# The tail of an on-chip softmax attention: the residual joins in PSUM, ScalarE compares two arrivals, GpSimd normalises

## The chip, the cores and the metric

One Trainium2 chip, all eight cores, one launch. Cores 2b and 2b+1 both compute batch entry b in full; only the last stage differs between them, where each makes one half of the 256 output columns. They exchange nothing. The metric is the device time in microseconds (us) of the slowest core.

## The reference, cut to what matters

```python
x = x + lightning_attention(layernorm(x))      # "layer 1"
x = x + routed_ffn(layernorm(x))               # ffn "a"
x = x + softmax_attention(layernorm(x))        # the stage whose end is changed
x = x + routed_ffn(layernorm(x))               # ffn "b"

# softmax_attention, end of it (B 4, T 1024, C 256, y has 64 columns)
y = softmax(masked q k^T / 4) @ v
return y @ Wo + bo

# routed_ffn: K = 64 of 1024 rows of each batch entry pass through the ffn
weights = x_normed @ W_r + b_r                                # one number per row
topk_vals, topk_idx = top_k(weights, 64)
selected = weights > topk_vals[:, -1]
processed = zeros.at[topk_idx].add(ffn(x_normed[topk_idx]) * gated weight)
return processed + x_normed * ~selected
```

## The kernel before, in words

Each core holds its batch entry as `x_sb`, 8 tiles of 128 rows with 256 columns and 8 spare columns for row statistics. The softmax attention is `causal_attention` (L1675). It works in two halves f of four tiles. Scores, exponentials and products with the values run in 48 steps (`NE`), and small pieces of work, the slots, are laid into these steps by `schedule()` (L1515). Each slot fills one of four PSUM banks `ps_f` in turn, and ScalarE (`BY_ACT`) or VectorE empties it. A slot is named by its kind, half and index. After step 47 the slots of the second half follow one another, and this is the tail that the change touches:

- Y(1,1) adds the parts of the value sums; VectorE divides (L1810 to L1820). U(1,0) turns y; ScalarE takes it as `yT` (L1933).
- O(1,0) and O(1,1) are y @ Wo, two tiles each (L2060). `add_output` (L1828) adds each bank to `x_sb` on VectorE. GpSimd has added the bias bo to `x_sb` long before (L1882, semaphore `bias_added`).
- `Router.statistics` (L117): for the two tiles of an arrival VectorE takes row statistics (L121), means and variances (L126), variance plus epsilon (L130), and the dot product of the centred row with W_r (L135). GpSimd takes the root (L142) and makes the routing weight of each row (L178).
- W(1,0) and W(1,1): TensorE spreads an arrival's weights over all partitions (L186), and ScalarE copies them into `weights_row` (L192).
- `Router.count` (L237): a row is selected if fewer than 64 of the 1024 weights are larger. VectorE compares a tile's weights with columns of `weights_row` and sums into `counts`.
- `compare_ahead`, `less_ahead`, `sum_ahead`, `take_sums` (L199, L206, L214, L225): for an arrival in `ahead` the comparison of its weights with the earlier arrivals is made on ScalarE (Sign, then Relu), both readings of it are used, and TensorE's product with minus ones gives the counts of the earlier tiles.
- The router of this stage has four arrivals, tiles (0,2), (1,3), (4,6), (5,7), numbered 0 to 3; only arrival 3 is in `ahead`. The first two are counted at step 39.
- The normalised rows `xn` of arrival 2 are made on ScalarE (L164 and L168), of arrival 3 on GpSimd (L150).

Each engine runs its own list in order; semaphores join them. `keep_warm` (L2105) are TensorE products whose result nobody reads, `WARM_TAIL` (L1512) says how many stand where. Then `select_ffn` "b" starts: L1318 and L1319 wait for all comparisons, L1320 adds up the counts, L1405 to L1408 number the chosen rows, L1330 makes the selection matrix, and L1420 gathers the normalised rows, for which it waits for `normed` of all arrivals (L1415), as L1335 does.

Of the kernel before, what the change touches and what calls it, by code (L numbers as in the profile page):

```python
# [62 lines left out]
class Router:  # L63
# [4 lines left out]

    def __init__(self, nc, ctx, m, tag, arrivals, ahead):
        def sb(name, shape, dt=F32):  # L70
# [4 lines left out]

        self.nc, self.m, self.arrivals, self.ahead = nc, m, arrivals, ahead
        self.starts = [sum(len(tiles) for tiles in arrivals[:a]) * P for a in range(len(arrivals) + 1)]
        self.counts = sb("counts", [P, T, len(arrivals) + len(ahead)])
# [37 lines left out]

    def statistics(self, dve, a, scraps):  # L117

        nc, x, tiles = self.nc, self.m.x, self.arrivals[a]
        for t in tiles:  # L120
            last = nc.vector.bn_stats(self.stats[:, t, :], x[:, t, 0:D])  # L121
        last.then_inc(self.stats_ready, 1)
        dve.wait_ge(self.stats_ready, a + 1)
        nc.vector.memset(self.carrier[:, :], 0.0)
        for t in tiles:
            last = nc.vector.bn_aggr(x[:, t, MEAN:MEAN + 2], self.stats[:, t, :])  # L126
        last.then_inc(self.moments_ready, 1)
        dve.wait_ge(self.moments_ready, a + 1)
        at = self.span(a)
        nc.vector.tensor_scalar(self.var_eps[:, at], x[:, at, VAR], EPS, None, ALU.add).then_inc(self.var_ready, 1)  # L130
        if a:

            dve.wait_ge(self.dots_ready, a)
        for i, t in enumerate(tiles):
            last = nc.vector.scalar_tensor_tensor(scraps[i], x[:, t, 0:D], x[:, t, MEAN:MEAN + 1], self.m.wr[:, :],  # L135
                                                  ALU.subtract, ALU.mult, accum_out=x[:, t, DOT:DOT + 1])
        last.then_inc(self.dots_ready, 1)
# [56 lines left out]
    def compare_ahead(self, act, a, row, results):  # L194

        earlier = self.starts[a]
        act.wait_ge(self.weights_ready, a + 1)
        for i, t in enumerate(self.arrivals[a]):
            self.nc.scalar.activation(results[i][:, 0:earlier], row[:, 0:earlier], ACT.Sign, bias=self.m.x[:, t, WEIGHT:WEIGHT + 1],  # L199
                                      scale=-1.0).then_inc(self.signs_ready, 1)  # L200

    def less_ahead(self, act, a, results):
        earlier = self.starts[a]
        for i in range(len(self.arrivals[a])):
# [3 lines left out]
    def sum_ahead(self, pe, a, results, bank):  # L208

        nc, n_arrived = self.nc, len(self.arrivals[a])  # L210
        pe.wait_ge(self.compared_ahead, self.tiles_ahead(a) + n_arrived)
        for n, t in enumerate(sum((list(tiles) for tiles in self.arrivals[:a]), [])):
            for i in range(n_arrived):
# [4 lines left out]
    def tiles_before(self, a):  # L218
        return [slice(0, self.arrivals[a][0])] if len(self.arrivals[a]) == 1 else [self.span(b) for b in range(a)]

# [7 lines left out]
    def count(self, dve, a, row, scraps):  # L228

        first, last = self.starts[a:a + 2]  # L230
        dve.wait_ge(self.counts_cleared, self.CLEARS)
        for t in sum((list(tiles) for tiles in self.arrivals[a if a in self.ahead else 0:a + 1]), []):
            if self.compares >= len(scraps):
# [1250 lines left out]
ST = SPAN // P  # L1484
# [26 lines left out]
WARM_X = {("X", 0, DK - 1): 4}  # L1511
WARM_TAIL = {"values": 4, ("Y", 1, 1): 3, ("U", 1, 0): 2, ("O", 1, 1): 14, ("W", 1, 0): 10, ("W", 1, 1): 16, "sums": 2}  # L1512

# [47 lines left out]


ATT_ARRIVALS = [list(range(f * ST + i, f * ST + ST, 2)) for f in range(2) for i in range(2)]

# [110 lines left out]
def causal_attention(nc, m, w, router, x_done, program, block, tag="c"):  # L1675
    with ExitStack() as ctx:
# [30 lines left out]
        weights_row, count_scraps = xnT[:, 0, :], [turned_a, turned_b]  # L1707
        ahead = [probs[:, i, :].bitcast(BF16) for i in range(2)]
        dot_scraps = [rot[:, i * D:(i + 1) * D] for i in range(2)]
# [19 lines left out]
        y_step = sem("y_step")  # L1729
        bias_added = sem("bias_added")  # L1730

        def tiles_of(f, i):
# [7 lines left out]
        def _(dve):  # L1740
# [80 lines left out]

            def add_output(f, i):

                slot = ("O", f, i)
                tiles = tiles_of(f, i)
                dve.wait_ge(bias_added, f + 1)
                dve.wait_ge(ring_filled, SLOT_NO[slot] + 1)
# [18 lines left out]
            for m in range(-1, NE + 1):  # L1846
                for kind, a, b in SCHEDULE[m]:
# [14 lines left out]
                    if kind == "Y":  # L1862
                        normalise(a, b)
                    if kind == "O":
                        add_output(a, b)
                        dve.wait_ge(ring_dve, taken_before((kind, a, b), False) + 1)
                        router.statistics(dve, 2 * a + b, dot_scraps)
                if m == COUNTED_AT:
# [8 lines left out]
        def _(pool):  # L1877
# [31 lines left out]
            for i in range(2, 4):  # L1909
                router.root(pool, i)  # L1910
                router.weigh(pool, i)
                if i == 2:
                    router.negate_root(pool, i)
            router.normalise(pool, nc.gpsimd, 3)

        @block.scalar
        def _(act):
            def take(slot):
# [13 lines left out]
                if kind == "U":  # L1932
                    nc.scalar.activation(yT[:, 2 * a:2 * a + 2, :].rearrange("p t c -> p (t c)"), src[:, 0:2 * P], ACT.Copy)\  # L1933
                        .then_inc(ring_act, 1)

            def high(f):
# [23 lines left out]
            for m in range(-1, NE + 1):  # L1960
# [3 lines left out]
                for slot in SCHEDULE[m]:  # L1964
                    if slot == ("X", 1, DK - 1):
                        high(0)
                    if slot[0] in BY_ACT:
                        take(slot)
                    if slot == ("W", 1, 0):
                        router.normalise_on_act(act, 2, 0)  # L1970
                if m == SECOND_HIGH_AT:
# [3 lines left out]

            act.wait_ge(ring_act, taken_before(("W", 1, 0), True) + 1)
            router.compare_ahead(act, 3, weights_row, ahead)
            router.less_ahead(act, 3, ahead)
            router.take_sums(act, 3, ps_y[0])

        @block.tensor
        def _(pe):
# [14 lines left out]
            def fill(slot):  # L1997
# [57 lines left out]
                if kind == "O":  # L2055
# [3 lines left out]
                    for n in range(2):  # L2059
                        last = nc.tensor.matmul(dst[:, n * D:(n + 1) * D], yT[up:up + CKV, 2 * a + n, :], w.wo[up:up + CKV, :],  # L2060
                                                start=True, stop=True)
                if kind == "W":
                    last = router.spread(pe, 2 * a + b, dst)
                last.then_inc(ring_filled, 1)

            def exp_piece(m):
# [41 lines left out]
            for m in range(-1, NE + 1):  # L2108
                if m == NE:
                    for n in range(NE - LAG, NE):  # L2110
                        value_piece(n)
                    keep_warm(WARM_TAIL["values"])
                for slot in SCHEDULE[m]:
                    fill(slot)
                    if m == NE:
                        keep_warm(WARM_TAIL.get(slot, 0))
# [3 lines left out]
                if LAG <= m < NE:  # L2120
                    value_piece(m - LAG)
            router.sum_ahead(pe, 3, ahead, ps_y[0])
            keep_warm(WARM_TAIL["sums"])

# [42 lines left out]
def build(nc, io, out):  # L2167
    with ExitStack() as program:
        m = Shared(nc, program)
        places = Places(nc, program)  # L2170
        router_a = Router(nc, program, m, "a", L1_ARRIVALS, L1_AHEAD)
        router_b = Router(nc, program, m, "b", ATT_ARRIVALS, (len(ATT_ARRIVALS) - 1,))
        block = program.enter_context(nc.Block())
# [44 lines left out]
```

## Time and profile before

| | |
|---|---|
| time of three runs, median | 378.27 us (378.22 to 379.53) |
| the profiled execution, its own time | 376.11 us |
| its span on the slowest core (core 0) | 374.4 us |
| spans of the other cores | 373.6 to 374.0 us |
| busy share over the span: PE, DVE, ACT, POOL | 96%, 73%, 60%, 55% |
| granted TensorE clock, mean of each core | 0.997 to 1.000 |

The span runs from the first to the last instruction of one execution. PE is TensorE, DVE VectorE, ACT ScalarE, POOL GpSimd. PE's share holds the `keep_warm` products too. Times in rows are counted from the start of the span. In the timeline two instructions of one group that overlap are merged: "x2" is their count, and the second number is from the start of the first to the end of the last.

### The profile page before, as it was taken

The page shows a single profiled execution, that of the slowest core. Times are in us where ns is not written, and L with a number is a line of the kernel's source. Part 1 is how long each engine was busy: PE and PEld are TensorE (multiplying, and loading weights), DVE is VectorE, ACT ScalarE, POOL GpSimd, SP SyncE. Part 2 cuts the span into 40 slices and gives each one's busy share as a digit, 9 for nine tenths or more (in the row PEclk, how much of TensorE's full clock was granted, in tenths as well). Part 3 has the DMA queues.
Part 4 walks back from the last instruction along what each step waited for, and adds up shares of the span by engine and source line. Part 5 has one row for each costly group of instructions (what it writes and reads, how often), then busy time and mean ns, then how long its engine had stood idle before and what let it go on. Part 6 is the DMA issues. An engine that isn't in the chain of part 4 may idle for free.

```text
span 374.4 us, 6495 instructions; the slowest of 8 cores (373.6 to 374.4 us)
## 1 busy us (share of the span) xinstructions
PE 361.2 (96%) x2169; PEld 276.5 (74%) x2169; DVE 272.0 (73%) x659; ACT 222.9 (60%) x485; POOL 207.6 (55%) x213
## 2 busy tenths in 40 slices
PE   7999999999999999999999999998999999989996
PEld 7886877778778868878777677777666777666675
DVE  3796797678768578679668888776756857871963
ACT  1797757376656466656475573634247597882443
POOL 3367576556765465566566776772157668750600
PEclk9999999999999999999999999999999999999999
DMA  7970102017020010000000000073000000000001
GB/s 184 287 253 4 56 3 70 2 18 250 20 70 2 0 58 0 2 2 0 2 0 2 1 1 3 1 202 109 0 0 3 0 3 0 0 2 0 3 0 58
DMA packets 9382, 15.59 MB, mean 42 GB/s; under 512 B 2563, under 2 KB 6276, under 8 KB 9222
## 3 DMA queue, kind: packets, MB, share of 16 engines
q1 hardware_dynamic: 8806, 14.92, 13.4%
q8 instruction: 18, 0.29, 0.3%
q10 hardware_dynamic: 544, 0.26, 0.2%
q14 instruction: 14, 0.11, 0.1%
HBM read 14.65 MB, written 0.52 MB: 41 GB/s over the span
## 4 chain that ended last, share of the span: by engine, by line
PE 76%; DVE 12%; ACT 5%; issue 3%; DMA 1%; POOL 1%; SPq 0%; DVEq 0%; POOLq 0%; ACTq 0%
PE proj L998 16%; PE ps_w L1109 12%; PE ps_o L1070 7%; PE ps_s L1049 7%; PE ps_o L1064 7%; PE ps_u L1083 5%; PE ps_y_c L2098 3%; DVE part_max_c L1793 2%; PE ps_b_c L2075 2%; PE ps_f_c L2013 2%; DVE qT L588 1%; ACT probs_hi_c L1949 1%; DMA x_sb<-in_x 1%; PE ps_f_c L2034 1%; ACT probs_c L1947 1%
## 5 line engine op out<-in xcount | busy, mean ns | idle before, releaser
L916 POOL TENSOR_TENSOR swapped<-swapped,sin_sb 128x512 f32<-128x512 f32 x40 | 53.2, 1335 | 36.8 <-ACT swapped L792 36.8
L940 POOL TENSOR_TENSOR v_dec_lo<-v_dec,v_dec_hi 128x512 fp32r<-128x512 f32 x28 | 36.2, 1294 | 37.4 <-ACT v_dec_hi L827 37.1
L998 PE MATMUL proj<-xnT_hi,wkq_hi 128*128 128x512 f32 x74 | 43.2, 584 | 0.1
L930 POOL TENSOR_TENSOR q_dec<-qT,outer_sb 128x512 f32<-128x512 f32 x28 | 40.9, 1462 | 4.1 <-DVE qT L588 2.5
L1906 POOL TENSOR_TENSOR probs_lo_c<-probs_c,probs_hi_c 128x512 fp32r<-128x512 f32 (+3 forms) x34 | 33.0, 995 | 9.5 <-ACT probs_hi_c L1949 9.2
L791 ACT ACTIVATE swapped<-proj 64x512 f32<-64x512 f32 x37 | 22.0, 595 | 25.8 <-PE proj L998 25.7
L836 ACT ACTIVATE oT_hi<-ps_o 128x512 fp32r<-128x512 f32 x28 | 16.6, 594 | 32.2 <-PE ps_o L1070 32.2
L816 ACT ACTIVATE v_dec<-v_rows,vdecay_sb 128x128 f32<-128x128 f32 x112 | 35.6, 389 | 0.3
L588 DVE TENSOR_TENSOR qT<-qT,swapped 128x512 f32<-128x512 f32 x32 | 32.5, 1036 | 1.5 <-POOL swapped L916 1.4
L1049 PE MATMUL ps_s<-qT,kT 128*128 128x512 f32 x64 | 33.3, 602 | 0.3 <-DVE qT L588 0.2
L630 DVE TENSOR_TENSOR oT_lo<-ps_o,oT_hi 128x512 fp32r<-128x512 f32 x28 | 19.3, 689 | 18.9 <-ACT oT_hi L836 18.8
L1070 PE MATMUL ps_o<-scores,v_rows 128*128 128x512 f32 x64 | 32.8, 594 | 0.0
L1109 PE MATMUL ps_w<-wo_hi,oT_hi 128*128 128x256 f32 x112 | 32.3, 289 | 0.0
L1109 PE MATMUL ps_w<-wo_hi,oT_lo 128*128 128x256 f32 x112 | 31.4, 280 | 0.0
L1109 PE MATMUL ps_w<-wo_lo,oT_hi 128*128 128x256 f32 x112 | 31.3, 280 | 0.0
L1064 PE MATMUL ps_o<-q_dec,state 128*128 128x128 f32 x224 | 30.0, 277 | 0.9 <-issue 0.9
L1947 ACT ACTIVATE probs_c<-ps_b_c 128x512 f32<-128x512 f32 (+3 forms) x48 | 24.8, 518 | 10.0 <-PE ps_b_c L2077 6.4
L1793 DVE TENSOR_REDUCE part_max_c<-ps_f_c 128x1 f32<-128x512 f32 (+3 forms) x48 | 23.9, 549 | 8.6 <-PE ps_f_c L2034 5.1
L998 PE MATMUL proj<-xnT_lo,wkq_hi 128*128 128x512 f32 x74 | 29.3, 396 | 0.0
L998 PE MATMUL proj<-xnT_hi,wkq_lo 128*128 128x512 f32 x74 | 29.2, 395 | 0.0
L1064 PEld LDWEIGHTS ps_o<-q_dec,state 128*128 128x128 f32 x224 | 27.4, 191 | 1.9 <-issue 1.6
L610 DVE TENSOR_TENSOR qT<-proj,cos_sb 128x512 f32<-128x512 f32 x29 | 19.8, 682 | 8.6 <-ACT swapped L792 8.6
(326 smaller groups left out, 965.6 us busy)
## 6 DMA issues: line engine op xcount, KB each, us to landing
raw_wo<-in_wo SPq DMA_DIRECT2D x4, 512.0 KB, 3.8
w<-in_w SPq DMA_DIRECT2D x2, 1024.0 KB
raw_kq<-in_wkq SPq DMA_DIRECT2D x3, 640.0 KB, 3.8
x_sb<-in_x SPq DMA_DIRECT2D x4, 256.0 KB, 5.8
rope_c<-in_a_rope SPq DMA_DIRECT2D x1, 1024.0 KB, 7.1
decay_sb<-in_decay SPq DMA_DIRECT2D x1, 768.0 KB, 10.9
outer_sb<-in_outer SPq DMA_DIRECT2D x1, 768.0 KB, 10.0
sel_in_c<-in_a_sel SPq DMA_DIRECT2D x1, 768.0 KB, 6.8
```

The costliest lines, as they stand in the source:

```text
L588: nc.vector.tensor_tensor(dst, dst, swapped[:, r % NSWAP, :], ALU.add).then_inc(roped, 1)
L816: last = nc.scalar.activation(v_dec[:, n % 2, j * DH:(j + 1) * DH], v_rows[:, f, g % 2, i, :], ACT.Copy, scale=vdecay[:, h:h + 1])
L916: nc.gpsimd.tensor_tensor(swapped[:, r % NSWAP, :], swapped[:, r % NSWAP, :], sin[:, f * HALF:(f + 1) * HALF], ALU.mult)\
L930: nc.gpsimd.tensor_tensor(q_dec[:, s % 2, :, :], qT[:, f, :, i * P:(i + 1) * P], outer[:, g * GROUP:(g + 1) * GROUP, :], ALU.mult).then_in ...
L940: nc.gpsimd.tensor_tensor(v_dec_lo[:, n % 2, :], v_dec[:, n % 2, :], v_dec_hi[:, n % 2, :].bitcast(F32), ALU.subtract)\
L998: last = nc.tensor.matmul(dst, lhs(k, a), rhs(k, b), start=i == 0, stop=i == len(PRODUCTS) - 1)
L1049: nc.tensor.matmul(ps_s[s % 2][:, :], kT[:, f, i * P:(i + 1) * P], qT[:, f, :, i * P:(i + 1) * P], start=True, stop=True).then_inc(scores_ ...
L1064: nc.tensor.matmul(ps_o[s % 2][:, j * P:(j + 1) * P], state[:, j, :], q_dec[:, s % 2, j, :], start=j == 0, stop=False)
L1070: nc.tensor.matmul(ps_o[s % 2][:, :], v_rows[:, f, g % 2, i, :], scores[:, s % 2, :], start=c == 0, stop=True)\
L1109: last = nc.tensor.matmul(out_bank(s)[:, c % 2 * D:(c % 2 + 1) * D], o[:, s % 2, j * P:(j + 1) * P], w, start=j == 0 and i == 0, stop=j == ...
L1793: nc.vector.tensor_reduce(w.part_max[:, h, i, s0 // SPAN:s0 // SPAN + 1], ps_f[SLOT_NO[slot] % NBANKS][:, 0:s1 - s0], AX.X, ALU.max).then_ ...
L1906: nc.gpsimd.tensor_tensor(probs_lo[:, m % RING, 0:n1 - n0], probs[:, m % RING, 0:n1 - n0], probs_hi[:, m % RING, 0:n1 - n0].bitcast(F32), ...
```

## The change

`Router` gets `covered`: for an arrival in `ahead`, up to which arrival ScalarE compares. Arrivals 2 and 3 are now both in `ahead`, and both are compared there with the first half only (512 columns); between themselves they are compared on VectorE. For the second half, x is no longer added on VectorE: TensorE multiplies it by the identity into the O bank ahead of y @ Wo, statistics and dot products read the bank, and ScalarE copies the sum to `x_sb` after them. GpSimd normalises both arrivals. The `keep_warm` products of the tail are placed anew, 36 in place of 51.

```diff
 class Router:
+        self.covered = {a: covered.get(a, a) for a in ahead}
...
-    def statistics(self, dve, a, scraps):
+    def statistics(self, dve, a, scraps, rows=None):
-        for t in tiles:
-            last = nc.vector.bn_stats(self.stats[:, t, :], x[:, t, 0:D])
+        rows = rows or [x[:, t, 0:D] for t in tiles]
+        for i, t in enumerate(tiles):
+            last = nc.vector.bn_stats(self.stats[:, t, :], rows[i])
...
-            last = nc.vector.scalar_tensor_tensor(scraps[i], x[:, t, 0:D], x[:, t, MEAN:MEAN + 1], self.m.wr[:, :],
+            last = nc.vector.scalar_tensor_tensor(scraps[i], rows[i], x[:, t, MEAN:MEAN + 1], self.m.wr[:, :],
...
     def compare_ahead / less_ahead:
-        earlier = self.starts[a]
+        earlier = self.starts[self.covered[a]]
     def sum_ahead:
-        for n, t in enumerate(sum((list(tiles) for tiles in self.arrivals[:a]), [])):
+        for n, t in enumerate(sum((list(tiles) for tiles in self.arrivals[:self.covered[a]]), [])):
     def count:
-        for t in sum((list(tiles) for tiles in self.arrivals[a if a in self.ahead else 0:a + 1]), []):
+        for t in sum((list(tiles) for tiles in self.arrivals[self.covered.get(a, 0):a + 1]), []):
...
-WARM_TAIL = {"values": 4, ("Y", 1, 1): 3, ("U", 1, 0): 2, ("O", 1, 1): 14, ("W", 1, 0): 10, ("W", 1, 1): 16, "sums": 2}
+WARM_TAIL = {("U", 1, 0): 2, ("O", 1, 1): 11, ("W", 1, 0): 8, ("W", 1, 1): 3, ("sums", 0): 10, ("sums", 1): 2}
+ATT_AHEAD = (2, 3)
...
-        ahead = [probs[:, i, :].bitcast(BF16) for i in range(2)]
+        ahead = {a: [probs[:, 2 * n + i, :].bitcast(BF16) for i in range(2)] for n, a in enumerate(ATT_AHEAD)}
...
         @block.vector
-                    if kind == "O":
-                        add_output(a, b)
+                    if kind == "O" and a == 0:
+                        add_output(b)
                         dve.wait_ge(ring_dve, taken_before((kind, a, b), False) + 1)
-                        router.statistics(dve, 2 * a + b, dot_scraps)
+                        router.statistics(dve, b, dot_scraps)
+                    if kind == "O" and a == 1:
+                        slot = (kind, a, b)
+                        dve.wait_ge(ring_filled, SLOT_NO[slot] + 1)
+                        router.statistics(dve, 2 + b, dot_scraps, [ps_f[SLOT_NO[slot] % NBANKS][:, n * D:(n + 1) * D] for n in range(2)])
...
         @block.gpsimd
             for i in range(2, 4):
                 router.root(pool, i)
                 router.weigh(pool, i)
-                if i == 2:
-                    router.negate_root(pool, i)
-            router.normalise(pool, nc.gpsimd, 3)
+            for i in range(2, 4):
+                pool.wait_ge(x_taken, i - 1)
+                router.normalise(pool, nc.gpsimd, i)
...
         @block.scalar
+            def take_x(i):
+                slot, tiles = ("O", 1, i), tiles_of(1, i)
+                act.wait_ge(router.dots_ready, 3 + i)
+                nc.scalar.activation(x_sb[:, tiles, 0:D], ps_f[SLOT_NO[slot] % NBANKS][:, :].rearrange("p (t d) -> p t d", d=D), ACT.Copy)\
+                  .then_inc(x_taken, 1)
...
+                    if slot == ("W", 1, 0):
+                        take_x(0)
                     if slot[0] in BY_ACT:
                         take(slot)
                     if slot == ("W", 1, 0):
-                        router.normalise_on_act(act, 2, 0)
+                        router.compare_ahead(act, 2, weights_row, ahead[2])
+                        router.less_ahead(act, 2, ahead[2])
...
-            act.wait_ge(ring_act, taken_before(("W", 1, 0), True) + 1)
-            router.compare_ahead(act, 3, weights_row, ahead)
-            router.less_ahead(act, 3, ahead)
-            router.take_sums(act, 3, ps_y[0])
+            take_x(1)
+            router.compare_ahead(act, 3, weights_row, ahead[3])
+            router.less_ahead(act, 3, ahead[3])
+            for n, a in enumerate(ATT_AHEAD):
+                router.take_sums(act, a, ps_y[n])
...
         @block.tensor
                     for n in range(2):
                         last = nc.tensor.matmul(dst[:, n * D:(n + 1) * D], yT[up:up + CKV, 2 * a + n, :], w.wo[up:up + CKV, :],
-                                                start=True, stop=True)
+                                                start=a == 0, stop=a == 0 or n == 1)
...
+            def add_x(i):
+                dst = bank_of(("O", 1, i))
+                pe.wait_ge(bias_added, 2)
+                for n in range(2):
+                    nc.tensor.matmul(dst[:, n * D:(n + 1) * D], ident[:, :], x_sb[:, ST + i + 2 * n, 0:D], start=n == 0, stop=False)
...
                         value_piece(n)
-                    keep_warm(WARM_TAIL["values"])
+                    add_x(0)
                 for slot in SCHEDULE[m]:
                     fill(slot)
+                    if slot == ("Y", 1, 1):
+                        add_x(1)
...
-            router.sum_ahead(pe, 3, ahead, ps_y[0])
-            keep_warm(WARM_TAIL["sums"])
+            for n, a in enumerate(ATT_AHEAD):
+                router.sum_ahead(pe, a, ahead[a], ps_y[n])
+                keep_warm(WARM_TAIL["sums", n])
...
-        router_b = Router(nc, program, m, "b", ATT_ARRIVALS, (len(ATT_ARRIVALS) - 1,))
+        router_b = Router(nc, program, m, "b", ATT_ARRIVALS, ATT_AHEAD, {ATT_AHEAD[1]: 2})
```

## Rows read from the trace of the kernel before

**Rows 1.** The chain of work that ended last: start us, length us, what.

```profile
346.81 0.70 DVE x_sb L1828
...
360.26 3.71 PE bank_b L1420 x32
```

**Rows 2.** VectorE's timeline, 344 to 359 us: start us, us, engine line op, out<-in, count.

```profile
344.13 0.36 DVE L1818 TENSOR_TENSOR y_c<-ps_f_c,y_scale_c 128x64 f32<-128x64 f32 x2
...
347.53 0.75 DVE L121 BATCH_NORM_STATS2 row_stats_b<-x_sb 128x6 f32<-128x256 f32 x2
...
349.50 0.68 DVE L1828 TENSOR_TENSOR x_sb<-x_sb,ps_f_c 128x512 f32<-128x512 f32 x1
...
352.17 0.47 DVE L237 TENSOR_SCALAR_CACHE_REDUCE turned_a_c<-xnT_c,x_sb 128x256 f32<-128x256 f32 x1
...
353.77 1.01 DVE L237 TENSOR_SCALAR_CACHE_REDUCE turned_a_c<-xnT_c,x_sb 128x768 f32<-128x768 f32 x1
...
355.64 1.28 DVE L237 TENSOR_SCALAR_CACHE_REDUCE turned_a_c<-xnT_c,x_sb 128x1024 f32<-128x1024 f32 x1
...
358.04 0.09 DVE L237 DVE_READ_ACCUMULATOR turned_b_c<-xnT_c,x_sb 128x1 f32 x1
```

**Rows 3.** GpSimd's timeline, 348 to 356 us, same columns.

```profile
348.85 0.86 POOL L142 TENSOR_TENSOR x_sb<-row_var_eps_b,minus_half 128x2 f32<-128x2 f32 x1 [16.24 <-DVE row_var_eps_b L130]
349.82 0.66 POOL L178 TENSOR_SCALAR x_sb<-x_sb,br 128x1 f32<-128x1 f32 x2
...
353.15 2.44 POOL L150 TENSOR_SCALAR xn<-x_sb 128x256 f32<-128x256 f32 x2
```

**Rows 4.** TensorE's timeline, 343 to 358 us, same columns.

```profile
343.68 0.95 PE L2105 MATMUL ps_b_c<-sel_c 128*128 128x512 f32 x3
...
350.62 0.40 PE L186 MATMUL ps_f_c<-ident,x_sb 128*128 128x128 f32 x2 [0.48 <-POOL x_sb L178]
350.78 2.55 PE L2105 MATMUL ps_b_c<-sel_c 128*128 128x512 f32 x10
...
357.32 0.45 PE L214 MATMUL ps_y_c<-minus_one_b,probs_c 128*128 128x1 bf16 x12
```

**Rows 5.** ScalarE's timeline, 351 to 358 us, same columns.

```profile
351.06 0.38 ACT L192 ACTIVATE xnT_c<-ps_f_c 128x256 f32<-128x256 f32 x1 [5.60 <-PE ps_f_c L186]
...
353.77 0.38 ACT L192 ACTIVATE xnT_c<-ps_f_c 128x256 f32<-128x256 f32 x1 [0.58 <-PE ps_f_c L186]
354.05 1.75 ACT L199 ACTIVATE probs_c<-xnT_c,x_sb 128x768 bf16<-128x768 f32 x2
355.70 1.56 ACT L206 ACTIVATE probs_c<-probs_c 128x768 bf16<-128x768 bf16 x2
357.81 0.30 ACT L225 ACTIVATE counts_b<-ps_y_c 128x2 f32<-128x2 f32 x3 [0.55 <-PE ps_y_c L214]
```

**Rows 6.** Groups by line and shape, TensorE: count, busy us, mean ns, idle before.

```profile
L1109 PE MATMUL ps_w<-raw_wo,sin_sb 128*128 128x256 f32 x24 | 5.8, 383 | 0.0
```

**Rows 7.** Groups by line and shape, VectorE, reads of SBUF and of PSUM.

```profile
L135 DVE SCALAR_TENSOR_TENSOR rot_c<-x_sb,wr 128x256 f32<-128x256 f32 x8 | 3.5, 478 | 0.0
...
L1347 DVE SCALAR_TENSOR_TENSOR vals_lo<-bank_a,xg_weight,vals_hi 128x256 fp32r<-128x256 f32 x1 | 0.5, 484 | 2.0 <-ACT vals_hi L1387 2.0
```

**Rows 8.** Groups by line and shape, ScalarE.

```profile
L1924 ACT ACTIVATE xnT_c<-ps_f_c 128x512 f32<-128x512 f32 x4 | 2.3, 591 | 10.6 <-PE ps_f_c L2004 10.6
...
L199 ACT ACTIVATE probs_c<-xnT_c,x_sb 128x768 bf16<-128x768 f32 x2 | 1.8, 926 | 0.0
L206 ACT ACTIVATE probs_c<-probs_c 128x768 bf16<-128x768 bf16 x2 | 1.6, 830 | 0.0
...
L199 ACT ACTIVATE v_dec<-raw_kq,x_sb 128x640 bf16<-128x640 f32 x1 | 0.8, 819 | 0.0
...
L206 ACT ACTIVATE v_dec<-v_dec 128x640 bf16<-128x640 bf16 x1 | 0.7, 736 | 0.0
```

**Rows 9.** Page part 2: granted TensorE clock in 40 slices, 9 is full.

```profile
PEclk9999999999999999999999999999999999999999
```

More of the change, by code:

```diff
@@ L63, with __init__ @@
 class Router:
-    def __init__(self, nc, ctx, m, tag, arrivals, ahead):
+    def __init__(self, nc, ctx, m, tag, arrivals, ahead, covered={}):
         def sb(name, shape, dt=F32):
@@ L202, in less_ahead @@
     def less_ahead(self, act, a, results):
-        earlier = self.starts[a]
+        earlier = self.starts[self.covered[a]]
         for i in range(len(self.arrivals[a])):
@@ L218, in tiles_before @@
     def tiles_before(self, a):
-        return [slice(0, self.arrivals[a][0])] if len(self.arrivals[a]) == 1 else [self.span(b) for b in range(a)]
+        return [slice(0, self.arrivals[a][0])] if len(self.arrivals[a]) == 1 else [self.span(b) for b in range(self.covered[a])]
     def take_sums(self, act, a, bank):
@@ L1730, in causal_attention @@
         bias_added = sem("bias_added")
+        x_taken = sem("x_taken")
         def tiles_of(f, i):
@@ L1820, in normalise, with add_output @@
                 last.then_inc(ring_dve, 1)
[L1822 to L1826, printed above, removed]
+            def add_output(i):
+                slot = ("O", 0, i)
+                tiles = tiles_of(0, i)
+                dve.wait_ge(bias_added, 1)
                 dve.wait_ge(ring_filled, SLOT_NO[slot] + 1)
```

## The prediction, made before the changed kernel had run

> **What bounds the kernel now.** I read the chain of waits first, then the timelines of the four engines over the tail. After the last products with the values, the chain goes through the O products and then stays on VectorE from 346.81 (first add of the output) until the counts are complete, with no other engine in it; 2 us later TensorE gathers the chosen rows at 360.26 [rows 1]. VectorE has hardly a gap in these 11.3 us: add, statistics, add, statistics, counts [rows 2]. ScalarE waits 5.60 us for the first spread weights and then ends its comparison in step with VectorE: its last copy of sums ends at 357.81 + 0.30 = 358.11 [rows 5], VectorE's last reading at 358.04 + 0.09 = 358.13 [rows 2]. So two chains end together, and what counts is how far the later of them moves. A wait of engine on engine is about 0.1 us in these rows.
>
> **The parts.** Times are on core 0's clock of the profiled execution.
>
> *Identity products.* Each of the two `add_x` is two fp32 products of 256 columns with 128 rows, which the trace writes as four records. The nearest row, fp32 products of that size, has 24 records in 5.8 us, 0.24 each [rows 6]: 0.97 us for four. Bounds: that, since nothing of this shape went faster, and 4 x 0.383 = 1.53 with no overlap. The first stands where four keep-warm products stood, 1.02 us at 0.255: nothing changes. The second stands where three stood, from 343.68 to 344.63 [rows 4]; it would end at 344.65, while U waits for y, complete at 344.13 + 0.36 = 344.49 [rows 2]. I take 0.05 us of delay, 0 to 0.6.
>
> *The adds.* Two `add_output` leave VectorE, from 346.81 to 347.53 and from 349.50 on for another 0.7 [rows 1, 2]. That is -1.4 us on VectorE.
>
> *Statistics from PSUM.* No row has BATCH_NORM_STATS2 reading PSUM. For the dot product there are near rows: 478 ns with SBUF, 484 ns with a PSUM operand of the same shape [rows 7]. I take 0 for all eight instructions, between 0 and 8 x 0.006 = 0.05 us by these rows. A block of statistics is 349.50 - 347.53 = 1.97 us long [rows 2].
>
> The Trainium skill, page "VectorE: DVE Perf Modes", section on the TRN2 errata, gives 58 cycles plus the elements for an SBUF source and 120 plus the elements for a PSUM source. By that rule eight instructions would cost 8 x 62 / 0.96 GHz = 0.52 us more. Rows 7 differ by 6 ns where the rule has 65, so I go by the rows; the rule's outcome is a rival below.
>
> *First arrival of the second half (2).* Statistics run from 346.86. The root starts 348.85 - 347.53 = 1.32 after them, the weights 0.97 after the root, ending 0.66 later [rows 2, 3], and the spread follows 0.14 later [rows 4], ScalarE's copy 0.44 after that [rows 5]. So: root 348.18, weights 349.15 to 349.81, spread 349.95, copy 350.39 to 350.77. ScalarE's new copy of x, 128x512, takes 0.59 [rows 8], from 348.95 (dot products done) to 349.54: it lies in ScalarE's idle time and delays nothing. VectorE is through both statistics at 346.86 + 2 x 1.97 = 350.80 and starts to count at 350.85.
>
> *Comparisons on ScalarE.* Sign takes 926 ns for 768 columns and 819 for 640, 0.84 ns a column; Relu 830 and 736, 0.73 a column [rows 8]. In pairs the second starts 0.825 (Sign, two starts in 355.70 - 354.05) and 0.73 (Relu, 1.56 - 0.83) after the first [rows 5]. Cut to 512 columns: 0.61 and 0.54. The four of arrival 2 run from 350.67 to 350.67 + 2 x 0.61 + 0.54 + 0.64 = 353.07. The two-pass normalising that stood here goes.
>
> *Second arrival (3).* Its statistics start at 348.83, so the root starts at 350.15 (GpSimd is free since 349.81), weights until 351.78, spread possible at 351.92. TensorE has eight keep-warm products from 350.11, until 352.15, so the spread is 0.2 late; its bank is full at 352.59. ScalarE is in the Relus until about 352.94: *this is the new wait.* Behind it the row copy runs 352.94 to 353.32, and VectorE waits for it. Next on ScalarE, in this order: copy of x (0.5, to about 353.75), Signs and Relus of arrival 3, ending 353.72 + 1.22 + 0.54 + 0.64 = 356.1, then the sums.
>
> *Counts on VectorE.* Arrival 2 against itself and all before: now only tiles 4 and 6, 2 x 0.935 = 1.87 (355.64 - 353.77), in place of 1.87 plus four of 0.40 [rows 2]. From 350.85 to 352.72. Then the wait until 353.41, 0.69 us. Then two of 0.40 (tiles 4, 6 against arrival 3, new) and two of 1.20 (358.04 - 355.64): until 353.41 + 3.2 + 0.09 = 356.70. VectorE's own sum is -1.4 (adds) -1.6 (four counts) +0.8 (two counts) = -2.2, of which the wait takes 0.7 back and the late U 0.05.
>
> *Sums.* TensorE's sum for arrival 2 fits in between; with its ten keep-warm products (2.55, [rows 4]) it is busy until about 355.9, under the 356.1 at which ScalarE's last Relu ends. The sum for arrival 3 has 8 products in place of 12; first product to ScalarE's copy was 357.81 - 357.32 = 0.49 [rows 4, 5], I take 0.42. ScalarE's copies of the last sums then end at 356.16 + 0.42 + 0.24 = 356.82. That is later than VectorE's 356.70 and sets the end; it was 358.13. Gain: 1.3 us.
>
> *GpSimd.* It loses the small negation and gets two tiles more: four of 1.22 (2.44 for two, [rows 3]), 4.9 us from 351.8; the second pair waits for ScalarE's second copy (353.75) and doesn't feel it. End 356.7. Who needs it is the gather, at 360.26 - 1.3 = 358.96: covered by 2.2 us. Each tile may cost up to 1.78 before it shows.
>
> After the counts nothing changes but a longer first reduction (48 for 40 elements). No DMA is moved; the SP queue isn't touched.
>
> Sum: 376.11 - 1.3 = 374.8 for an execution like the profiled one. The median of the runs is 2.2 us above that; the change sits inside the span, so I take the same difference from it: 378.27 - 1.3 = 377.0.
>
> **Rivals.**
>
> *PSUM reads are dearer* by 0.065 each. Four instructions lie ahead of the weights of arrival 2 and all eight ahead of the counts, so both chains slip by up to 0.52: gain 0.8, 377.5. For it: the statistics instruction itself has no PSUM row. Against: [rows 7].
>
> *ScalarE is quicker than scaled.* The end is ScalarE's chain: two row copies, two x copies, four Signs, four Relus. If the pairs of 512 columns overlap more, 0.1 us for each of eight, it ends 0.8 earlier, the wait of VectorE goes too, and the gain is 2.1: 376.2. Against: two sizes in the trace lie on one line.
>
> *GpSimd becomes the bound.* Four normalisings beside VectorE's counts. At 2.5 us a tile they would end at 361.8, 1.6 us behind the old start of the gather: 379.9. It is slower than before from 2.1 us a tile. Against: the same instruction ran at 1.22 beside the same counts [rows 3].
>
> *The slower side: TensorE's clock.* It was granted in full, 2.4 GHz, in all 40 slices [rows 9]; the tail now has 36 keep-warm products, not 51. If an emptier stretch drops it to 1.2 GHz and it is still there at the gather, the gather's 3.71 us [rows 1] double: +3.7 - 1.3 = +2.4, 380.7. It decides when TensorE idles longer than it did: 0.48 us ahead of the first spread [rows 4]. By my times the gaps are 0.4 (349.5 to 349.95), under 0.1 and 0.2, so I don't expect it.
>
> **How the numbers follow.** Forecast 0.70; dearer PSUM reads 0.10; quicker ScalarE 0.12; GpSimd 0.03; clock 0.05. The forecast's own bounds: 0.6 us less gain if the second identity product isn't hidden, 0.5 more if the pairs pack tighter, and about 0.5 us either way for medians of three runs (they spanned 1.3 us): 376.0 to 378.1. With the neighbours the range is 375.9 to 378.5. 0.5%, about what a measurement of this kernel can tell from no change, is 1.9 us: the forecast's 1.3 lies inside it. Faster by more: 0.12 from quicker ScalarE and 0.12 from the forecast's spread, 0.24. Slower by more: clock and most of GpSimd, 0.07. Within: 0.69.
>
> **What would show it.** Right: no add between the O products and the first statistics; statistics blocks of 1.97 us with instructions near 418 and 478 ns; one gap of 0.5 to 0.9 us on VectorE ahead of a 256-column count, released by ScalarE's row copy; the reduction of the counts 1.2 to 1.4 us earlier, released by ScalarE's copy of sums; GpSimd done 2 us ahead of the gather. Wrong: statistics instructions at 480 to 540 ns; a gather that waits for GpSimd; a PEclk digit under 9; U later by over 0.3 us; or the counts 1.3 us earlier with the end not moved.

## The result, and the profile after

The changed kernel takes 377.71 us (median of 19 runs, beside 379.28 us for the kernel before in 19 runs of the same series). The ratio is 0.9960, 95% interval 0.9950 to 0.9971: 1.5 us less, 1.1 to 1.9. Two later series gave 0.9962 [0.9948, 0.9975] and 0.9960 [0.9945, 0.9974]. Forecast were 1.3 us less, a ratio of 0.9966. It is within the 0.5% that the prediction called its limit, on the faster side. The ratios leave out executions in which the cores of a die ran at a far lower clock throughout, as one of these 19 did (408.99 us).

The span of the profiled execution says the opposite: 376.2 us against 374.4. TensorE's clock was granted at less than full in early slices of it, far ahead of the changed code. That was so in every execution of the changed kernel in this series (mean granted clock 0.991 or less on cores 4 to 7 each time), and not in the two later series (0.996 or more on every core), whose profiles have spans of 373.1 and 372.8 us. For the kernel before the clocks of this series are not on record, but its median lies 2.7 to 3.2 us above those of the later series (376.05 and 376.55 us), and the changed kernel's 2.7 to 2.9 above its own (374.78 and 374.99): both were slower by about as much, and the ratio is the same in all three. The page of the first profile:

```profile
span 376.2 us, 6490 instructions; the slowest of 8 cores (373.7 to 376.2 us)
...
PEclk9989999998898999999999999999999999999999
```

So the tail has to be read from a point of its own. I take the start of ScalarE's last copy of value sums (the row `sumsT_c`), which lies behind all unchanged work, as zero. Up to the reduction of the counts it is 16.16 to 16.18 us on all eight cores before, and 14.59 to 14.61 on all eight after: 1.57 us less, with a scatter of 0.02. From there to the gather it is 1.97, and from the gather to VectorE's low part of the ffn's values (L1347 before) 9.08, in both. No span is as sharp as this interval. A coarser measure, which holds the whole kernel, is the span averaged over the eight cores and the runs of a series: it fell from 373.90 to 372.43 us and from 374.01 to 372.50 in the two later series, by 1.5 both times. The device time is longer than the slowest core's span, by 1.7 us before and by 1.9 after in both series, so 0.2 us of the gain is lost outside the spans; no run shows to what.

VectorE after, on core 4: start us, us, engine line op, out<-in, count, and in brackets what ended an idle time. The copy of sums starts at 345.27.

```profile
347.34 0.36 DVE L1822 TENSOR_TENSOR y_c<-ps_f_c,y_scale_c 128x64 f32<-128x64 f32 x2
349.96 0.76 DVE L123 BATCH_NORM_STATS2 row_stats_b<-ps_f_c 128x6 f32<-128x256 f32 x2 [2.26 <-PE ps_f_c L2078]
...
351.93 0.76 DVE L123 BATCH_NORM_STATS2 row_stats_b<-ps_f_c 128x6 f32<-128x256 f32 x2
...
353.89 1.01 DVE L239 TENSOR_SCALAR_CACHE_REDUCE turned_a_c<-xnT_c,x_sb 128x768 f32<-128x768 f32 x1
...
356.37 0.48 DVE L239 TENSOR_SCALAR_CACHE_REDUCE turned_a_c<-xnT_c,x_sb 128x256 f32<-128x256 f32 x1 [0.54 <-ACT xnT_c L194]
...
359.57 0.08 DVE L239 DVE_READ_ACCUMULATOR turned_b_c<-xnT_c,x_sb 128x1 f32 x1
359.87 0.20 DVE L1322 TENSOR_REDUCE count<-counts_b 128x8 f32<-128x48 f32 x1 [0.21 <-ACT counts_b L227]
```

The add that stood ahead of each block in [rows 2] is gone; the statistics read `ps_f_c` and a block still takes 351.93 - 349.96 = 1.97 us. There is one new gap, 0.54 us, released by ScalarE's row copy, and the reduction of the counts now waits 0.21 us for ScalarE's copy of sums, where [rows 2, 5] had both engines done within 0.02.

ScalarE after, same columns; the rows answer to [rows 5]:

```profile
352.04 0.60 ACT L1947 ACTIVATE x_sb<-ps_f_c 128x512 f32<-128x512 f32 x1 [3.37 <-DVE rot_c L137]
353.42 0.39 ACT L194 ACTIVATE xnT_c<-ps_f_c 128x256 f32<-128x256 f32 x1 [0.78 <-PE ps_f_c L188]
353.70 1.33 ACT L201 ACTIVATE probs_c<-xnT_c,x_sb 128x512 bf16<-128x512 f32 x2
354.93 1.14 ACT L208 ACTIVATE probs_c<-probs_c 128x512 bf16<-128x512 bf16 x2
355.97 0.37 ACT L194 ACTIVATE xnT_c<-ps_f_c 128x256 f32<-128x256 f32 x1
356.23 0.59 ACT L1947 ACTIVATE x_sb<-ps_f_c 128x512 f32<-128x512 f32 x1
356.71 1.33 ACT L201 ACTIVATE probs_c<-xnT_c,x_sb 128x512 bf16<-128x512 f32 x2
357.94 1.14 ACT L208 ACTIVATE probs_c<-probs_c 128x512 bf16<-128x512 bf16 x2
...
359.53 0.24 ACT L227 ACTIVATE counts_b<-ps_y_c 128x2 f32<-128x2 f32 x2 [0.32 <-PE ps_y_c L216]
```

From 353.42 ScalarE has no gap but the 0.32 us in which TensorE makes the last sums. Its second row copy at 355.97 carries no wait of its own: it was ready, and ScalarE came late from the Relus.

GpSimd after, and the gather that needs it (TensorE):

```profile
351.29 0.70 POOL L144 TENSOR_TENSOR x_sb<-row_var_eps_b,minus_half 128x2 f32<-128x2 f32 x1 [15.47 <-DVE row_var_eps_b L132]
...
354.77 4.84 POOL L152 TENSOR_SCALAR xn<-x_sb 128x256 f32<-128x256 f32 x4
```

```profile
361.85 3.79 PE L1422 MATMUL bank_b<-onehot,xn 128*128 128x64 f32 x32
```

The four normalisings end at 359.61, 2.24 us ahead of the gather. The root takes 0.70, against 0.86 in [rows 3].

### The profile page after: what moved, and what is told of

It is laid out like the page before. It is cut to its first block, busy times and chain, and to the rows that moved or that the text cites. A ratio compares the mean times of both kernels' runs of the same rounds, so it can differ in the third digit from the quotient of the medians.

```text
span 376.2 us, 6490 instructions; the slowest of 8 cores (373.7 to 376.2 us)
## 1 busy us (share of the span) xinstructions
PE 363.6 (97%) x2166; PEld 278.7 (74%) x2166; DVE 270.2 (72%) x653; ACT 223.9 (60%) x488; POOL 209.4 (56%) x215
## 4 chain that ended last, share of the span: by engine, by line
PE 82%; ACT 6%; DVE 6%; issue 3%; DMA 1%; POOL 1%; SPq 0%; DVEq 0%; POOLq 0%; ACTq 0%
PE proj L1000 17%; PE ps_w L1111 12%; PE ps_o L1072 7%; PE ps_s L1051 7%; PE ps_o L1066 7%; PE ps_u L1085 5%; PE ps_y_c L2123 4%; PE ps_b_c L2100 2%; PE ps_f_c L2031 2%; PE ps_f_c L2052 2%; ACT probs_hi_c L1963 1%; ACT probs_c L1961 1%; DMA x_sb<-in_x 1%; PE bank_a L1422 1%; PE bank_b L1422 1%
## 5 line engine op out<-in xcount | busy, mean ns | idle before, releaser
L1000 PE MATMUL proj<-xnT_hi,wkq_hi 128*128 128x512 f32 x74 | 44.1, 596 | 0.0
```

The source lines that it names most:

```text
L1000: last = nc.tensor.matmul(dst, lhs(k, a), rhs(k, b), start=i == 0, stop=i == len(PRODUCTS) - 1)
```

## The experiments

Each is a small edit of the changed kernel. "Interval" is the one above: 16.17 us before, 14.60 after. "Mean span" is the span averaged over cores and runs. Ratios are to the kernel before, run in the same series. The numbers of keep-warm products, and smaller edits that go with those shown, are left out of the cuts.

**1. The join alone.** Ahead is arrival 3 only, against 768 columns; arrival 2 is normalised on ScalarE, and 16 keep-warm products stand behind W(1,1), as in the kernel before.

```diff
-ATT_AHEAD = (2, 3)
+ATT_AHEAD = (3,)
-                        router.compare_ahead(act, 2, weights_row, ahead[2])
-                        router.less_ahead(act, 2, ahead[2])
+                        act.wait_ge(x_taken, 1)
+                        router.normalise_on_act(act, 2, 0)
```

> Only the PSUM join (identity products, statistics from the bank, ScalarE's copy of x); comparisons and normalising as in the kernel before (arrival 3 alone ahead, against 768 columns; arrival 2 normalised on ScalarE in two passes). The measure is the interval on one core from the start of ScalarE's last copy of value sums to the start of the reduction of the counts: 16.17 us before, 14.60 after. Theory A (the tail is the later of two nearly equal chains, and the join's 1.4 us leave VectorE alone): ScalarE becomes the last, since its two-pass normalising (1.84) now stands ahead of the second row copy: copy at 5.55 us after the O products, copy of x, two Signs of 768 (1.65), two Relus (1.56), sums (0.5 + 0.3) end at 10.4; interval 15.1, 1.1 us less than before, and VectorE waits for ScalarE's copy of sums. Rival B (VectorE alone sets the end): all of 1.4 us, interval 14.8, released by VectorE.

Measured: interval 15.14 to 15.17, ratio 0.9973 [0.9960, 0.9987]. VectorE's part of the trace:

```profile
355.50 1.27 DVE L239 TENSOR_SCALAR_CACHE_REDUCE turned_b_c<-xnT_c,x_sb 128x1024 f32<-128x1024 f32 x1
357.37 0.19 DVE L1322 TENSOR_REDUCE count<-counts_b 128x8 f32<-128x40 f32 x1 [0.59 <-ACT counts_b L227]
```

1.01 us less, not 1.4, and VectorE waits 0.59 us for ScalarE at the end. The mean span fell by as much, from 374.07 to 373.07. Theory A. What the join takes off VectorE is partly waited away, since ScalarE ended level with it.

**2. The split of comparisons alone.**

```diff
-                    if kind == "O" and a == 1:
-                        ...
+                    if kind == "O":
+                        add_output(a, b)
+                        router.statistics(dve, 2 * a + b, dot_scraps)
-                    add_x(0)
+                    keep_warm(4)
-            take_x(1)
```

> Only the new split of comparisons and GpSimd's normalising; x is added on VectorE and read from SBUF as before, keep-warm products where the identity products were. Theory A: VectorE's second statistics end 5.36 us after the O products as before, then 1.87 + 0.15 wait + 3.2: interval 15.5 to 15.6, 0.6 to 0.7 us less than before, last is VectorE. The two parts alone (1.1 and 0.6) then add up to about the 1.57 of both. Rival B (the split is what brings the gain, the join only makes room that is waited away): interval under 15.0. GpSimd's root: 0.86 us if it shares something with VectorE's reads of two SBUF operands, as in the kernel before; 0.70 as after, if that has another cause.

Measured: interval 15.52 to 15.54, 0.64 less; 1.01 + 0.64 = 1.65 against 1.57 for both. Theory A again. GpSimd's root row here and in the join alone:

```profile
349.27 0.86 POOL L144 TENSOR_TENSOR x_sb<-row_var_eps_b,minus_half 128x2 f32<-128x2 f32 x1 [16.25 <-DVE row_var_eps_b L132]
```

```profile
348.23 0.70 POOL L144 TENSOR_TENSOR x_sb<-row_var_eps_b,minus_half 128x2 f32<-128x2 f32 x1 [15.47 <-DVE row_var_eps_b L132]
```

So the shorter root comes with the reads of PSUM. The ratio, however, was 0.9998 [0.9988, 1.0008], where 0.64 us would be 0.9983. It was run again:

> The split of comparisons alone once more, whose interval fell by 0.64 us while its ratio was 0.9998 [0.9988, 1.0008]. If that ratio was scatter ahead of the tail: now 0.998 to 0.999. If something ahead of the tail costs 0.5 us in this kernel: 1.0 again, and the mean start of its tail 0.4 us or more later than that of the kernel before.

Measured: interval 15.51 to 15.54 once more, ratio 0.9991 [0.9982, 1.0001]. The mean start of the tail over the cores is 341.46 us, against 341.78 in a new profile of the kernel before, so no cost ahead of the tail shows; but the ratio still lies between the two outcomes. The new profile:

> The kernel before, unchanged, for a profile beside the others of this series and as a measure of scatter: interval 16.17 us on every core, ratio to itself within 0.9985 to 1.0015. Its cores' starts of the tail (ScalarE's last copy of value sums) tell by how much the part ahead of the tail differs between kernels: if that part is untouched by the edits, the mean over the eight cores is within 0.2 us of that of the others.

Measured: interval 16.15 to 16.17 on all cores, ratio to itself 0.9997 [0.9988, 1.0007]. But the tail's start ran from 340.80 to 342.94 us over its cores, so that the expected 0.2 us for the mean doesn't hold even between profiles of unchanged front parts. The slowest core of eight sets the time, and where its tail starts scatters by up to 2 us. The mean spans, which this scatter touches less, do settle it: 374.07 to 373.57 us in the first series and 374.01 to 373.47 in the second, 0.5 less both times (the standard error of each mean is 0.04 to 0.06). The kernel keeps 0.5 of the 0.64 us, then. The ratio shows less of it, since 0.2 to 0.3 is lost outside the spans, as above: the device time exceeds the slowest core's span by 2.0 us here and by 1.8 and 1.7 before.

**3. ScalarE's row copy first.** Between the Relus of arrival 2.

```diff
-                        router.less_ahead(act, 2, ahead[2])
+                        router.less_ahead(act, 2, ahead[2], [0])
+                    if slot == ("W", 1, 1):
+                        router.less_ahead(act, 2, ahead[2], [1])
```

> The kernel after, with ScalarE's row copy of arrival 3 moved between the two Relus of arrival 2, so that VectorE's wait of 0.54 us for it shrinks. Theory A (ScalarE's own chain is the last, by 0.12 us): VectorE ends its counts 0.4 us earlier, the reduction of counts starts at the same time or up to 0.06 later, interval 14.6 to 14.66. Rival B (VectorE's wait costs the time): interval 14.2.

Measured: interval 14.64 to 14.66, ratio 0.9976 [0.9967, 0.9986].

```profile
353.14 0.48 DVE L239 TENSOR_SCALAR_CACHE_REDUCE turned_a_c<-xnT_c,x_sb 128x256 f32<-128x256 f32 x1
...
357.16 0.20 DVE L1322 TENSOR_REDUCE count<-counts_b 128x8 f32<-128x48 f32 x1 [0.73 <-ACT counts_b L227]
```

VectorE's gap ahead of the 256-column count is gone, and all of it comes back as a longer wait for ScalarE's sums, 0.73 in place of 0.21. The new wait that the prediction named was real and cost nothing in itself. ScalarE's chain is the one that ends last. The ratio alone would say 0.9 us less than before, where the interval says 1.52; the mean span fell by 1.39, from 374.07 to 372.68, so most of what is missing lies in the scatter of the slowest core and outside the spans.

**4. No keep-warm products in the tail.**

```diff
-WARM_TAIL = {("U", 1, 0): 2, ("O", 1, 1): 11, ("W", 1, 0): 8, ("W", 1, 1): 3, ("sums", 0): 10, ("sums", 1): 2}
+WARM_TAIL = {("sums", 0): 0, ("sums", 1): 0}
```

> The kernel after without any keep-warm product between the values and the counts (36 taken out). The clock rival of the prediction: TensorE idles over 2.5 us ahead of the first spread and again behind it; if the granted clock falls to 1.2 GHz and is still there at the gather, its 3.7 us become up to 7.4 and the products behind it double too, 3 to 9 us slower than after. Against: if it doesn't fall, the same time as after, or 0.1 less since the spreads no longer wait for keep-warm products.

Measured: 381.39 us against 376.37, ratio 1.0142 [1.0118, 1.0166], 5.0 us slower than before and, by the two ratios (1.0142 - 0.9960), 6.8 slower than after. TensorE's rows, then the stretches of core 0 (from:to us, length, busy us and instructions of PE, PEld, DVE, ACT, POOL, granted clock, DMA share, GB/s):

```profile
349.15 0.40 PE L188 MATMUL ps_f_c<-ident,x_sb 128*128 128x128 f32 x2 [3.02 <-POOL x_sb L180]
...
359.14 7.09 PE L1422 MATMUL bank_b<-onehot,xn 128*128 128x64 f32 x32
```

```profile
340.00:345.00 5.00, 5.00 (x28) 3.59 (x26) 0.57 (x3) 0.60 (x1) 0.00 (x0) 1.00 0.00 0
345.00:350.00 5.00, 1.42 (x11) 1.06 (x10) 3.13 (x17) 0.98 (x2) 1.35 (x3) 0.90 0.00 0
350.00:352.00 2.00, 0.70 (x4) 0.29 (x2) 1.88 (x7) 1.56 (x4) 1.81 (x4) 0.50 0.00 0
...
362.00:366.00 4.00, 4.00 (x20) 4.00 (x20) 0.00 (x0) 0.00 (x0) 0.00 (x0) 0.50 0.00 0
```

Behind an idle time of 3 us the granted clock is at 0.50, its 1.2 GHz level, and it is still there at the gather, which takes 7.09 us in place of 3.79. So it is on seven of the eight cores; on core 3 the clock was full again from 362 us on and the gather took 4.46. The interval itself grows by 0.3 at most (14.61 to 14.87), and the gather starts 3.09 us behind the reduction, not 1.97. The clock rival's mechanism exists, then; the 36 products of the changed kernel are enough to keep it away. With them the longest idle time in the tail is 0.30 us.

**5. Three normalisings more on GpSimd**, into a scratch that nobody reads.

```diff
+                if i == 3:
+                    for k in range(3):
+                        nc.gpsimd.tensor_scalar(turned_scrap[:, k, :], x_sb[:, 4, 0:D], ...)
                 router.normalise(pool, nc.gpsimd, i)
```

> The kernel after with three normalisings of a tile more on GpSimd (into a scratch that nobody reads) ahead of those of arrival 3. Theory: the four normalisings end 2.24 us ahead of the gather, three more of 1.21 are 3.63, so the gather starts 1.4 us later and the kernel takes 1.4 us more than after. If GpSimd were bound in some other way already, all 3.6 would show; if the gather didn't wait for it, nothing.

Measured: interval 14.60 to 14.62, and the gather 3.38 to 3.42 us behind the reduction, 1.4 later, as the cover of 2.24 us says. But the kernel takes 380.74 us, 6 more than after in the same series (374.78). TensorE on core 0 and core 1:

```profile
359.51 6.68 PE L1422 MATMUL bank_b<-onehot,xn 128*128 128x64 f32 x32 [1.33 <-POOL xn L152]
```

```profile
358.71 3.79 PE L1422 MATMUL bank_b<-onehot,xn 128*128 128x64 f32 x32 [1.35 <-POOL xn L152]
```

The same idle time, and on core 0 the gather is at the lower clock, on core 1 not. Core 0's stretches beside it:

```profile
356.00:358.00 2.00, 1.72 (x20) 1.02 (x18) 1.35 (x5) 1.51 (x3) 2.00 (x2) 1.00 0.00 0
358.00:360.00 2.00, 0.67 (x6) 0.49 (x5) 0.57 (x3) 0.00 (x0) 1.45 (x2) 1.00 0.00 0
360.00:362.00 2.00, 2.00 (x12) 2.00 (x11) 1.75 (x7) 0.00 (x0) 0.00 (x0) 0.50 0.00 0
```

In this execution three of the eight cores fell (0, 3 and 7), the other five had the same 1.35 us of idle time and kept the clock, and the slowest core sets the time. In the other of the two executions, of 380.84 us, all eight cores show a mean granted clock of 0.984 to 0.989, as the three do here, and spans of 376.6 to 378.8 us. My expectation missed this: it charged the delay and forgot what an idle TensorE brings. The two rivals that the prediction kept apart are one chain of events.

**6. Signs without Relus.** The sum of the signs, halved, on half the constant is the same count; only two equal weights of different rows would count half.

```diff
-                last = nc.tensor.matmul(bank[:, t:t + 1], results[i][:, n * P:(n + 1) * P], self.m.minus_one_b[:, :],
+                last = nc.tensor.matmul(bank[:, t:t + 1], results[i][:, n * P:(n + 1) * P], (self.m.half_b if self.signs else self.m.minus_one_b)[:, :],
-                        router.less_ahead(act, 2, ahead[2])
-            router.less_ahead(act, 3, ahead[3])
```

> The kernel after with ScalarE's four Relus left out: the signs are summed as they are with the factor one half on top of half the constant, which is the same count unless two weights of different rows are equal (such a pair would count half). So ScalarE's row copy of arrival 3 stands right behind the two Signs of arrival 2. Theory A (later of two chains; ScalarE's was last by 0.12 and now ends some 1.5 us earlier): row copy at 5.45 to 5.55 us after the O products, limited by the spread, VectorE's wait nearly gone (under 0.1), VectorE alone is last: interval 13.9 to 14.0, 0.65 less than after. Rival B (VectorE's end is tied to something else than the row copy, as GpSimd or the keep-warm products): above 14.4.

Measured: interval 13.84 to 13.86, ratio 0.9945 [0.9930, 0.9960]. VectorE is last. The step from after is 0.75 us, 0.1 over the expected 0.65. That much is not the Relus' doing: one keep-warm product fewer stands ahead of the second spread, which starts 9.68 us behind the copy of sums, not 9.80. And 0.1 of it is lost again, as the gather comes 2.08 us behind the reduction, not 1.97.

**7. Signs, and 768 columns for arrival 3.** The kernel above with `{ATT_AHEAD[1]: 3}`.

> As the kernel with signs, and arrival 3 is compared on ScalarE with arrival 2 as well (768 columns, not 512), so VectorE loses the two 256-column counts (0.8 us). Theory A: VectorE would end at 8.3 us after the O products, ScalarE's two Signs of 768 (1.65) and the sums end at 8.5, so ScalarE is last again by about 0.2: interval 13.2 to 13.4, 1.3 less than after; ratio to before 0.992 to 0.993. Rival B: GpSimd's four normalisings (end 9.65 after the O products, gather 2.0 behind the counts' reduction at 8.65) begin to bind: the gather later than 1.97 behind the reduction.

Measured: interval 13.57 to 13.59, ratio 0.9949 [0.9937, 0.9962]; ScalarE last, VectorE waits 0.57 us for its sums. The size was off by 0.2: the sum of twelve products and its three copies took 0.79 us, where I had 0.6. The gather stayed 1.97 behind, so GpSimd didn't bind. In time this kernel didn't separate from the one before it, as 0.27 us can't at this width of interval; the mean spans are 371.75 and 371.52 us, 0.23 apart.

**8. The same, with ScalarE's second copy of x earlier.**

```diff
                         router.compare_ahead(act, 2, weights_row, ahead[2])
+                        take_x(1)
...
-            take_x(1)
             act.wait_ge(ring_act, taken_before(("W", 1, 0), True) + 1)
```

> The kernel with signs and 768 columns, with ScalarE's second copy of x moved ahead of the row copy of arrival 3, into the 0.35 us for which ScalarE waits for the spread there. Theory A (ScalarE's chain is last by 0.57 us): its chain gets 0.35 us shorter, the row copy comes 0.13 later, which VectorE has room for; interval 13.2 to 13.3, 2.9 us less than before. Rival B: the later row copy makes VectorE the last, interval above 13.5. Ratio to before 0.992 to 0.993.

Measured: interval 13.10 to 13.13, ratio 0.9933 [0.9920, 0.9945], 374.14 us against 376.55. The gather is 2.13 behind the reduction, not 1.97, so 2.9 us less up to the gather; the mean span is 371.38, 2.6 less than before. The interval is 0.1 under the expected 13.2: the row copy came 0.02 us later, not 0.13, and the Signs behind it start 10.40 us behind the copy of sums, not 10.87, so ScalarE's chain got 0.47 shorter. The reduction now carries no wait: VectorE's counts and ScalarE's last copy of sums end within 0.1 us of each other. The changed kernel in the same series:

> The changed kernel beside the kernel before of this series: interval 14.60, gain in the median 1.3 to 1.6 us.

Measured: interval 14.60 to 14.61, 374.99 us, ratio 0.9960 [0.9945, 0.9974]. And in the series of experiments 5 to 7:

> The changed kernel once more, beside the others of this series, for a ratio to before under their conditions. All theories: interval from ScalarE's last copy of value sums to the reduction of the counts 14.60 us on every core; ratio 0.996.

Measured: interval 14.60 to 14.61, 374.78 us against 376.05, ratio 0.9962 [0.9948, 0.9975].

So the last version beats both kernels in the median, by 0.67% and, in the same series, by 0.85 us; the intervals of the two ratios, [0.9920, 0.9945] and [0.9945, 0.9974], touch at one end.

## Why the prediction came out as it did, step by step

- *Which chain is last.* Right. Two chains end together before; after, ScalarE's is last. Experiments 1 and 3 show it: what VectorE gains alone is waited away, in part (1) or whole (3).
- *Identity products.* Both were hidden. The delay of U that I charged with 0.05 us was zero: O starts 3.55 us behind the copy of sums in both profiles, and the first statistics start at 4.69, where the add started at 4.75. Together 0.11 us better than charged.
- *The adds.* 1.4 us left VectorE, as said.
- *Statistics from PSUM.* Taken at no cost by [rows 7]; measured in the changed kernel, by shape (VectorE: count, busy us, mean ns, idle before):

```profile
L137 DVE SCALAR_TENSOR_TENSOR rot_c<-x_sb,wr 128x256 f32<-128x256 f32 x4 | 1.8, 480 | 0.0
L137 DVE SCALAR_TENSOR_TENSOR rot_c<-ps_f_c,x_sb,wr 128x256 f32<-128x256 f32 x4 | 1.8, 478 | 0.0
L123 DVE BATCH_NORM_STATS2 row_stats_b<-ps_f_c 128x6 f32<-128x256 f32 x4 | 1.5, 421 | 2.3 <-PE ps_f_c L2078 2.3
L123 DVE BATCH_NORM_STATS2 row_stats_b<-x_sb 128x6 f32<-128x256 f32 x4 | 1.5, 419 | 0.1
```

  One kernel has both sources side by side: -2 and +2 ns. The rival of dearer reads is out. The Trainium skill ("VectorE: DVE Perf Modes", the section on the TRN2 errata) puts 62 cycles, 65 ns, between the two sources; the trace doesn't agree for these two instructions.
- *Weights of arrival 2.* The root was mis-sized: 0.70 us, charged as 0.86. Only 0.07 of it arrives: the weights need the dot products too, and these now end with the root. The row copy came 3.46 us behind the start of the statistics, not 3.53.
- *Comparisons scaled to 512 columns.* Sign 0.615 a piece for 0.61, Relu 0.52 for 0.54. The line through two sizes held; the rival of a quicker ScalarE is out.
- *The new wait.* Where it was said, released by the row copy, 0.54 us for the 0.69 forecast. Experiment 3 shows what the prediction only implied, that removing it gains nothing.
- *End of the counts.* 14.60 us behind the copy of sums for 14.86 forecast (356.92 - 342.06). The missing 0.26 are the 0.11, the root's 0.07, and 0.08 on ScalarE behind its first row copy. VectorE's own end lay 0.12 ahead of ScalarE's, as forecast.
- *GpSimd.* Cover 2.24 us, forecast 2.2; the price of losing it was mis-sized. I gave 1.6 us at 2.5 us a tile; experiment 5, with 1.4 us of delay, cost 6, because the clock fell too.
- *Clock.* Full through the tail. My point from which it decides, an idle time over 0.48 us, was too strict: with the split alone TensorE idles 1.15 us ahead of the first spread on all eight cores, and the gather still takes 3.79 us on each; in experiment 5 five cores kept the clock over 1.35 us, three lost it, and in its other execution all eight did.
- *From the span to the time.* The difference was taken over from the span as it is; 0.2 us of it is lost outside. The time itself, 377.71 us for 377.0 forecast, lies in the stated range, but 1.0 us of it is the series, in which the kernel before took 379.28 and not the 378.27 that the forecast started from. That the range held it is in part luck; the difference of the two kernels is what tests the sum.

The sum was 0.2 to 0.3 us short of the gain, all of it in terms of under 0.12 us.

## What to carry to other kernels

Where two engines end level, work out both chains and forecast the later one: here taking 1.4 us from one engine gave 1.0, and only with work taken from the other did it pass on. A wait in the middle of a chain that isn't last can be removed without any gain, and a change of 1.5 us in 377 is best read from an interval between two fixed points of the trace, which repeated to 0.02 us where the start of the tail scattered by 2; the mean of all cores' spans then says how much of it the kernel keeps. And an idle time of TensorE ahead of a block of its work can cost more than its length, as the 1.35 us of experiment 5 did and the 1.15 us of experiment 2 did not: give the clock a price of its own.

## What the runs showed of the hardware that I had not expected

- GpSimd's root of two columns takes 0.86 us while VectorE's dot products read two SBUF operands, and 0.70 while they read PSUM and SBUF (experiments 1 and 2). Only the pairing was shown, not its cause.
- In the other direction, VectorE's `chosen`, 0.17 us in the changed kernel, took 0.34 in experiment 8 and 0.27 in experiment 6, where GpSimd was still normalising. That is the 0.16 and the 0.1 us by which the gather came later there. Not each instruction is hit: in experiment 7, beside the same normalisings, `chosen` kept its 0.17 on all eight cores, and `passed` took 0.46 in place of 0.16, which delayed nothing. Experiment 8:

```profile
355.44 0.34 DVE L1328 TENSOR_SCALAR chosen<-count 128x8 bf16<-128x8 f32 x1
355.69 0.16 DVE L1329 TENSOR_SCALAR passed<-count 128x8 f32<-128x8 f32 x1
```

```profile
351.58 4.84 POOL L154 TENSOR_SCALAR xn<-x_sb 128x256 f32<-128x256 f32 x4
```

  The 256- to 1024-column counts beside the same normalisings kept their 0.48 to 1.28 us.
- The same 1.35 us of idle time on TensorE went with a fallen clock on three cores of one execution and a full one on five; what differed between them no row shows.
